# A four-layer recurrent kernel: the first x chunk, the first scan's weights and the place of norm's matmuls are rearranged

## What was changed

x's first chunk of two steps becomes two chunks of one step. The input weight and the state weight of the first scan are two transfers with a semaphore each, both on ScalarE's queue; small moves to SyncE's queue, behind x's first chunk. The warm-up is 9 matmuls instead of 12. Step 0's state product is recorded before step 1's input product. Norm's matmuls move from step 3 to step 7, and VectorE's first guess of the reciprocal root, which reads them, from step 5 to step 9.

```diff
-X_CHUNKS = ((0, 2), (2, 4), (4, 8), (8, 16), (16, 32), (32, 48), (48, 64))
+X_CHUNKS = ((0, 1), (1, 2), (2, 4), (4, 8), (8, 16), (16, 32), (32, 48), (48, 64))
...
-        w0_loaded = sem("w0_loaded")
+        wx_loaded = sem("wx_loaded")
+        wh_loaded = sem("wh_loaded")
...
             for i, (first, end) in enumerate(X_CHUNKS):
-                if i == 4:
+                if i == 1:
+                    sp.dma_start(small[:, :], a["small"]).then_inc(small_loaded, 16)
+                if i == 5:
                     half = Z0 + 6
...
-            act.dma_start(w0[:, :, :, :], a["w0"]).then_inc(w0_loaded, 16)
-            act.dma_start(small[:, :], a["small"]).then_inc(small_loaded, 16)
+            act.dma_start(w0[:, 0, :, :], a["w0"][:, 0, :, :]).then_inc(wx_loaded, 16)
+            act.dma_start(w0[:, 1, :, :], a["w0"][:, 1, :, :]).then_inc(wh_loaded, 16)
             act.dma_start(y[:, :, :], a["y"]).then_inc(y_loaded, 16)
...
-                if t == 5:
+                if t == 9:
                     first_guess()
...
             pe.wait_ge(ones_ready, 1)
-            keep_warm(12)
-            pe.wait_ge(w0_loaded, 16)
+            keep_warm(9)
+            pe.wait_ge(wx_loaded, 16)
             rnn_input(0)
-            rnn_input(1)
             pe.wait_ge(small_loaded, 16)
+            pe.wait_ge(wh_loaded, 16)
             for t in range(T):
...
+                if t == 0:
+                    rnn_input(1)
                 if t + 2 < T:
                     rnn_input(t + 2)
-                if t == 3:
+                if t == 7:
                     pe.wait_ge(squares_ready, 1)
```

## The computation

```python
def _L0_cond_ref(x, h0, Wx, Wh, b):            # a plain recurrence
    xW_t = jnp.swapaxes(jnp.einsum('ntd,dh->nth', x, Wx) + b, 0, 1)
    def step(prev_h, xw):
        next_h = jnp.tanh(prev_h @ Wh + xw)
        return (next_h, next_h)
    _, h_t = jax.lax.scan(step, h0, xW_t)
    return jnp.swapaxes(h_t, 0, 1)

def _L1_cond_ref(Efou, y, weight):             # a product with normed, modulated weights
    w = scale * weight[:, :, :, 0] * y[:, None, :]
    dnorm = jax.lax.rsqrt(jnp.sum(w * w, axis=2, keepdims=True) + 1e-08)
    w = w * dnorm
    ...

x = x + _L0_cond_ref(x, cond_1024, L0_cond_Wx, L0_cond_Wh, L0_cond_b)
x = x + _L1_cond_ref(x, cond_1024, L1_cond_weight)
x = x + _L2_cond_ref(x, cond_1024, ...)        # a gated scan, state carried on every fourth step
x = x + _L3_cond_ref(x, cond_1024, ...)        # a second gated scan
```

## Where the time went without the edit

| | us |
|---|---|
| three runs, median (lowest to highest) | 735.91 (734.73 to 736.75) |
| profiled execution, its own time | 735.19 |
| span of its trace | 733.3 |
| TensorE busy (10580 matmul passes) | 709.4 (97%) |
| VectorE, ScalarE, GpSimd busy | 502.8, 426.1, 386.5 |
| chain of waits: share of TensorE / DMA / VectorE / ScalarE | 88% / 4% / 3% / 2% |
| granted clock, mean over the span | 0.994 |

### Profiler output for the unedited kernel

One profiled execution on the slowest core, in us unless ns is written; L12 is line 12 of the kernel. 1 busy time (PEld: TensorE's weight loads), 2 busy tenths in 40 slices (PEclk: granted clock), 3 DMA queues, 4 the chain that ended last, 5 costly groups with the idle time before them and its releaser, 6 DMA issues.

```text
span 733.3 us, 24966 instructions
## 1 busy us (share of the span) xinstructions
PE 709.4 (97%) x10580; PEld 669.7 (91%) x10580; DVE 502.8 (69%) x1185; ACT 426.1 (58%) x1085; POOL 386.5 (53%) x486
## 2 busy tenths in 40 slices
PE   9999999699899999999999999999999999999995
PEld 8999997244799999999999999999999999999994
DVE  3686642663477777777777777777777777777774
ACT  2336435600366666666666766666666666666663
POOL 1400092001166666666676766767666666666664
PEclk9999999899999999999999999999999999999999
DMA  9964535254301010101010110101010110100010
GB/s 365 392 219 159 158 130 177 97 188 169 118 17 46 24 46 16 46 16 49 22 45 24 38 46 24 46 17 46 17 53 16 46 43 20 46 2 32 2 38 23
DMA packets 44239, 56.40 MB, mean 77 GB/s; under 512 B 2912, under 2 KB 36448, under 8 KB 43104
## 3 DMA queue, kind: packets, MB, share of 16 engines
q1 hardware_dynamic: 43552, 53.75, 20.7%
q10 hardware_dynamic: 576, 1.06, 0.4%
HBM read 29.63 MB, written 25.17 MB: 75 GB/s over the span
## 4 chain that ended last, share of the span: by engine, by line
PE 88%; DMA 4%; DVE 3%; ACT 2%; POOL 1%; issue 1%; SPq 0%; ACTq 0%; POOLq 0%; DVEq 0%
PE bank L688 88%; ACT bank L417 2%; DMA w1T<-in_w 2%; DMA x_rows<-X 1%; DVE h_hi L595 1%; DVE h_lo L622 1%; DVE p_state L595 1%; DMA E<-x_rows 1%; ACT outT L417 0%; POOL x_lo L385 0%; SPq L248 0%; SPq L239 0%; POOL w1sq L321 0%; POOLq L41 0%; POOL X L378 0%
## 5 line engine op out<-in xcount | busy, mean ns | idle before, releaser
L688 PE MATMUL bank<-x_hi,W_hi 128*128 128x128 f16 x1536 | 219.5, 219 | 4.0 <-POOL x_lo L385 2.6
L688 PE MATMUL bank<-x_hi,W_lo 128*128 128x128 f16 x1536 | 219.5, 219 | 0.0
L688 PE MATMUL bank<-h_hi,W_hi 128*128 128x128 f16 x1340 | 185.7, 219 | 0.8
L688 PE MATMUL bank<-h_hi,W_lo 128*128 128x128 f16 x1340 | 185.6, 219 | 0.0
L688 PEld LDWEIGHTS bank<-x_hi,W_hi 128*128 128x128 f16 x1536 | 150.2, 98 | 5.5 <-POOL x_lo L385 3.0
L688 PEld LDWEIGHTS bank<-x_hi,W_lo 128*128 128x128 f16 x1536 | 150.3, 98 | 0.0
L688 PE MATMUL bank<-x_lo,W_hi 128*128 128x128 f16 x1536 | 148.4, 219 | 0.0
L417 ACT ACTIVATE bank<-bank,small,undo_sum 128x128 f32<-128x128 f32 x286 | 106.2, 429 | 69.7 <-PE bank L688 68.8
L688 PEld LDWEIGHTS bank<-h_hi,W_hi 128*128 128x128 f16 x1340 | 130.7, 98 | 3.4 <-DVE h_hi L595 3.4
L688 PE MATMUL bank<-h_lo,W_hi 128*128 128x128 f16 x1340 | 129.6, 219 | 3.5 <-DVE h_lo L622 3.5
L688 PEld LDWEIGHTS bank<-h_hi,W_lo 128*128 128x128 f16 x1340 | 131.1, 98 | 0.0
(11 more groups left out here) (89 smaller groups left out, 1291.0 us busy)
## 6 DMA issues: line engine op xcount, KB each, us to landing
l_rows<-mod SPq DMA_DIRECT2D x32, 256.0 KB, 2.0
L1T<-l_rows SPq DMA_DIRECT2D x64, 128.0 KB, 2.1
x_rows<-X SPq DMA_DIRECT2D x30, 256.0 KB, 3.0
E<-x_rows SPq DMA_DIRECT2D x30, 256.0 KB
out_x<-X SPq DMA_DIRECT2D x15, 512.0 KB, 2.6
X<-in_x SPq DMA_DIRECT2D x3, 2048.0 KB, 26.0
E<-in_w SPq DMA_DIRECT2D x1, 1792.0 KB, 17.3
E<-in_w SPq DMA_DIRECT2D x1, 1536.0 KB, 13.8
```

Of the source, the lines that this page charges most:

```text
L688: return nc.tensor.matmul(dst, lhsT, rhs, start=start, stop=True, skip_group_check=True)
```

## A guess before measuring

TensorE was taken to bound the kernel to the first scan's end; 0.71 + 0.67 = 1.4 us off 735.9 gave 734.5 us, range 733.2 to 736.3, with 0.78 for within 0.3%.

## On the chip

The kernel needs nearly the same time, 0.14% less.

The changed kernel took 734.68 us (median of 22 runs, 733.39 to 735.68) against 735.55 us (22 runs, 733.98 to 737.06): a ratio of 0.9986, 95% interval 0.998 to 0.9992, which is 0.6 to 1.5 us less. The profiled execution's span went from 733.3 to 732.2 us.

What follows compares the result with a forecast made beforehand.

Steps and rivals of the forecast that it cites:

- the wait for the squares: First scan, ahead of norm's matmuls: TensorE's 0.71 us idle for the squares of w1T, ready at 15.33 us, would come off.
- The start: Before the first input product: six warm-up passes fewer would save 0.67 us, given the first weight in by about 4.8 us.
- four steps later the squares are long there: Norm's matmuls at step 7, steps of about 1.79 us: the squares would be ready and the matmuls themselves only move.
- small, moved behind a smaller x chunk, has time as well: Transfers at the start: small, moved behind a smaller x chunk, would still land in time; no size given.
- the quick pace of 0.11 us: Warm-up: each of the six dropped passes counted at the pace of the passes that follow, 0.89 / 8 = 0.11 us.
- The way in which it could end slower: Later x chunks leave TensorE waiting at steps 1 and 2, and VectorE's first add slips: 738.3 us; slower 0.05.

## Looking back

### Why the prediction was right in the time and wrong in its sum

The forecast was 734.5 us, within 0.3% of the time before; measured were 734.68 and, timed again, 734.85 us, a gain of about 1.0 us (ratio 0.9986, interval 0.998 to 0.9992). The main cause of the gain, as the profiled pair shows it, is the wait for the squares of w1T ahead of norm's matmuls: it cost the first scan 0.98 us and is gone. The starting stretch, forecast to give 0.67 us more, gave nothing that the traces show.

That the time came so near was partly luck. Of the forecast sum, 0.71 + 0.67 = 1.4 us, one term was too small and the other, in the traces, too large; and the forecast went out from 735.91 us, the median of three runs, where 22 runs of the kernel before have 735.55.

- **The wait for the squares, forecast 0.71 us, was 0.98 us.** The forecast took the idle time of the row. Between step 1's and step 4's state product TensorE had needed 7.23 us for seven groups of 0.893 us, 6.25 us; the rest is what the wait cost, with the lost overlap of 0.17 us between groups and 0.10 us in the first group after it. The kernel before with nothing but norm's matmuls moved to step 7 ended its first scan 1.10 us earlier.
- **That the move removes the wait was half of it.** The forecast argued that four steps later the squares are long there. They were; but in the changed kernel they would have been there at step 3 as well. w1T landed at 8.4 us instead of 14.1, since small had left its queue: with small put back ahead of it w1T landed at 14.0 us. With norm's matmuls back at step 3 in the changed kernel nothing waited for the squares, done at 9.57 us, and the first scan ended 0.88 us earlier than before. Two parts of the change each remove the same wait, so their worth counts once.
- **The start, forecast 0.67 us, gave -0.03 us in the profiled pair.** Right was that six warm-up passes could go only with the smaller weight transfer: it landed at 4.0 us, and the first input product began at 4.98 instead of 5.46 us. With nine warm-up matmuls alone, TensorE waited 0.72 us for w0. The step that failed is the sentence that small, moved behind a smaller x chunk, has time as well. Small had, but x's chunk behind it had not: steps 2 and 3 of x landed at 8.1 us instead of 6.3, and step 2's input product needs them. So even with quick passes it could not begin before 8.1 us, where the kernel before began it at 8.24. In the first profile of the changed kernel slow passes alone had already held it up to 8.28 us; in its second it stood waiting for that landing. In six further profiles, of the changed kernel again and of kernels with one part undone or one part alone, step 1's state product began at about the same time, held by this or another landing (w0 near 5.4, x's steps 2 and 3 at 8.1 to 8.3, small at 6.3 us) or by slow passes:

| kernel | first input product, us | step 1's state product, us | last tanh, us |
|---|---|---|---|
| before | 5.46 | 9.14 | 115.57 |
| before, norm's matmuls at step 7 | 5.44 | 9.02 | 114.47 |
| before, 9 warm-up matmuls | 5.49 | 9.16 | 115.80 |
| changed | 4.98 | 9.17 | 114.62 |
| changed, second profile | 4.98 | 9.14 | 114.59 |
| changed, norm's matmuls at step 3 | 4.98 | 9.23 | 114.69 |
| changed, 12 warm-up matmuls | 5.28 | 9.35 | 114.80 |
| changed, small on ScalarE's queue | 4.93 | 9.15 | 114.61 |

  The first product's start moves by 0.56 us, that of step 1's state product only by 0.33 us and not along with it. All kernels but the two that kept the wait end the scan between 114.47 and 114.80 us.
- **The pace of the passes hid it.** The forecast counted every pass at the quick pace of 0.11 us. A float32 pass took 421 ns in the first microseconds and 275 ns later, and the starts of two passes lay about 0.21 and 0.11 us apart, near the ratio of the clock's two levels, 1.2 and 2.4 GHz; the profile's clock row shows full speed there all the same. In the kernel before the passes quickened at about 4.5 us. In the first profile of the changed kernel they did at about 6.3 us, so that most of its first input product ran at the slow pace and eight passes took 1.51 us instead of 0.89. That took back 0.62 us, more than the 0.48 us by which it began earlier. In its second profile it was about 5.5 us, and step 2's input product then waited 0.2 us for x. The end of the slow pace differs between executions of one kernel; where the slow pace ends early, the landing of x's steps 2 and 3 caps the gain. The Trainium skill, "TensorE: Matmul & The Clock Gate", Part 1, says that the same kernel shows a different number of slow matmuls from run to run; these two traces agree, with 6.3 and 5.5 us.
- **The way in which it could end slower** was that the later x chunks leave TensorE waiting. It was the right mechanism, at the wrong price: it did not make the kernel slower but capped the start's gain.

How far the time bears this out: the profiled pair has 0.95 us at the end of the first scan, 0.98 us at TensorE's restart on the second layer and 1.1 us at the end of the span. The times of kernels with one part alone follow less well. With norm's matmuls moved alone the kernel took 734.95 us, a ratio of 0.9995 whose interval, 0.9986 to 1.0004, doesn't exclude that nothing changed; with the rest of the change and norm's matmuls at step 3 it took 735.1 us (0.9989, 0.9981 to 0.9998). With small put back on ScalarE's queue it took 735.77 us (1.0003, 0.9995 to 1.0012), no gain, although its first scan ended as early as the changed kernel's. Runs with the same mean granted clock, 0.994, compare more closely, though they are few: norm's matmuls moved alone took 734.23 us (mean of 3) against 735.21 (19 of the kernel before, timed with it), but small put back took 735.22 (3) against 735.22 (9). The first agrees with the account. The second speaks against its being the whole of it: where that kernel loses 1 us behind the first scan stays open.

What the start is worth on the average of many executions stays open too: with 12 warm-up matmuls the changed kernel took 735.47 us and with 9 it took 734.85 and 734.68 us, a difference of the size of the 0.67 us that were forecast, but the intervals of their ratios overlap (0.9987 to 1.0005, and 0.9978 to 0.9995). An execution whose passes stay slow for long can gain from fewer of them, which no trace here shows.

Behind the first scan, executions differ by more than the whole gain. From the last tanh to TensorE's restart the eight traces have 19.9 to 21.6 us, filled by transfers. From the restart, before which TensorE had stood idle (6.1 us in the changed kernel's first profile), to the end of the second layer's products they have 49.8 to 51.4 us: least where the granted clock from 137 to 140 us was 0.72, and more where it was 0.50 to 0.60 (1.0 is the level of 2.4 GHz, 0.5 that of 1.2). And TensorE's last long stretch, 72 passes, took longer in the changed kernel's second profile, where the granted clock was 0.59 from 722 to 724 us, than in its first, where it was 1.00; why it fell there no run shows:

```profile
721.22 4.21 PE bank L691 x72
```

```profile
721.41 5.83 PE bank L691 x72
```

### What to carry to other kernels

Before two savings are added, ask whether each alone would remove the same wait; here an earlier w1T and a later consumer did, and 0.98 us counts once. A gain that one stage's trace shows is not yet a gain in the time: put back small, and the first scan ended as early, but the kernel was no faster. When a small transfer is moved ahead on a queue, cost every transfer behind it and not only the moved one: 137 KB ahead of x's chunk cost that chunk 1.8 to 2.0 us, and the gain at the start went with it. Read a start-up saving where the steady pace begins (here step 1's state product), not at the first product.

### What the runs showed of the hardware

- The 137 KB of small, put ahead of y and w1T on ScalarE's queue or moved to SyncE's, shifted w1T's landing by 5.6 us, between 14.0 and 8.4 us, far more than its own bytes take at the 399 GB/s that flowed between 3 and 4 us of the kernel before (137 KB / 399 GB/s is about 0.35 us). The Trainium skill, "DMA: Bandwidth & Descriptors", section "Issuing engines are not separate DMA queues", says that transfers issued from either engine run on the same DMA engines and interleave. The trace of the kernel before agrees: in that microsecond 64 packets of ScalarE's queue and 67 of SyncE's ran.
- The packets ran nearly one to one, the bytes did not. Between 3 and 4 us ScalarE's queue moved 0.26 MB and SyncE's 0.14; between 7 and 11 us, with 183 and 193 packets, 0.27 and 1.45 MB. So ScalarE's queue went from 0.26 to 0.07 MB per us as SyncE's packets became larger, and by that later rate I estimate 2 us for 137 KB. That w1T, pushed back by small, fell into this stretch is a likely reason for the large shift; no run took it apart.
- A wait shown as 0.71 us idle cost TensorE 0.98 us from start to start.
